# Expert weight loads waited for by twos instead of one by one

## The edit

`load_in_turn` issues up to two block loads and then waits for both (by expert, as each expert has a semaphore of its own), where it issued one and waited for it. Blocks 5 to 11 go as (5,6), (7,8), (9,10), (11), then 12 alone, (13,14), (15,16), (17), (18,19). Nothing else changes.

```diff
                 def load_in_turn(k0, k1):
 
-                    for k in range(k0, k1):
-                        load_blocks(pool, k, k + 1)
-                        n = k + 1 - max(B0[expert_of(k)], EARLY - 1)
-                        pool.wait_ge(d_we[expert_of(k)], 16 * n)
+                    for k in range(k0, k1, 2):
+                        end = min(k + 2, k1)
+                        load_blocks(pool, k, end)
+                        for e in sorted({expert_of(i) for i in range(k, end)}):
+                            n = min(end, B0[e + 1]) - max(B0[e], EARLY - 1)
+                            pool.wait_ge(d_we[e], 16 * n)
```

## The program it belongs to

```python
h = x @ down_w + down_b
topv, topi = jax.lax.top_k(softmax(x @ router_w + router_b - COST_LAMBDA * cost), 2)
gate = softmax(topv)
for k in range(2):
    mask = one_hot(topi[..., k], E)
    acc = 0
    for e, (w1, b1, w2, b2) in enumerate(expert_params):
        hm = h * mask[..., e:e + 1]
        acc = acc + (gelu(gelu(hm) @ w1 + b1) @ w2 + b2)
    out = out + acc * gate[..., k:k + 1]
out = out + 0.1 * (gelu(gelu(h) @ shared_w1 + shared_b1) @ shared_w2 + shared_b2)
out = out @ up_w + up_b + (gelu(x) @ core_w + core_b)
```

## Baseline

| | |
|---|---|
| median of 3 runs | 818.19 us (816.86 to 819.73) |
| profiled execution | 815.18 us |
| its span | 813.5 us |
| TensorE busy | 737.1 us (91%) |
| VectorE, ScalarE, GpSimd busy | 504.3, 357.7, 210.7 us |
| mean granted clock | 0.974 |
| chain that ended last: TensorE / DMA | 20% / 6% of the span |

### Its profile

The page is one execution under the profiler, slowest core; times in us unless marked ns, Lnnn a source line. Parts: engine busy times, 40 slices in busy tenths (PEclk is TensorE's granted clock), DMA queues, the critical chain, the costliest instruction groups (busy, mean ns, idle before and its releaser), DMA issues. The chain is left out here.

```text
span 813.5 us, 14654 instructions
## 1 busy us (share of the span) xinstructions
PE 737.1 (91%) x4969; PEld 651.4 (80%) x4969; DVE 504.3 (62%) x1228; ACT 357.7 (44%) x680; POOL 210.7 (26%) x216
## 2 busy tenths in 40 slices
PE   5967898999999999999999999887898899999998
PEld 1747797887897888888888787776787899999865
DVE  3787757846856656766765765737644354545776
ACT  3733554454445345445445444334443444444411
POOL 1122105325314313422522512012001011260530
PEclk9988999999999999999999999899999999999989
DMA  7739727517617615815825714584356777441243
GB/s 292 261 93 327 241 52 231 171 55 223 204 36 206 199 65 155 259 60 150 242 76 148 239 61 104 127 365 159 121 184 249 277 258 257 158 122 40 72 137 117
DMA packets 77359, 138.18 MB, mean 170 GB/s; under 512 B 11729, under 2 KB 47978, under 8 KB 74354
## 3 DMA queue, kind: packets, MB, share of 16 engines
q1 hardware_dynamic: 59346, 95.18, 36.9%
q0 software_dynamic: 6096, 28.32, 10.1%
q10 hardware_dynamic: 11856, 13.90, 6.0%
HBM read 62.37 MB, written 49.82 MB: 138 GB/s over the span
## 5 line engine op out<-in xcount | busy, mean ns | idle before, releaser
L1089 PE MATMUL ps_pv<-v_rows,att 128*128 128x96 f32 x1024 | 135.8, 278 | 6.9 <-ACT att L621 6.1
L1089 PEld LDWEIGHTS ps_pv<-v_rows,att 128*128 128x128 f32 x1024 | 128.9, 197 | 9.1 <-issue 6.4
L621 ACT ACTIVATE att<-ps_a 128x512 f32<-128x512 f32 x128 | 76.3, 596 | 115.5 <-PE ps_a L1069 115.5
L852 DVE TENSOR_REDUCE rowmax<-ps_s 128x2 f32<-128x512 f32 x128 | 88.2, 690 | 62.0 <-PE ps_s L1041 60.9
L527 POOL TENSOR_TENSOR passage<-half_src,passage 128x512 fp32r<-128x512 f32 x44 | 56.6, 1292 | 168.6 <-ACT passage L627 166.1
L981 PE MATMUL ps_mm<-early,xt_or_ght 128*128 128x512 f32 x172 | 76.4, 444 | 8.5 <-DVE xs L846 2.8
L1499 DVE CAST hid_hi<-hid_f 128x256 fp32r<-128x256 f32 x118 | 35.6, 302 | 72.3 <-ACT hid_f L1427 71.4
L1069 PE MATMUL ps_a<-stacks 100*128 100x256 f32 x256 | 59.9, 316 | 11.5 <-issue 7.1
L169 POOL DMA_INDIRECT slots_scratch<-gh_tok,slot_idx x32 | 32.0, 999 | 143.3 <-DVE slot_idx L161 119.5
L982 PE MATMUL ps_mm<-early,xt_or_ght 128*128 128x512 f32 x172 | 68.7, 400 | 0.0
L983 PE MATMUL ps_mm<-early,xt_or_ght 128*128 128x512 f32 x172 | 68.7, 399 | 0.0
(11 more groups left out here) (360 smaller groups left out, 1827.8 us busy)
## 6 DMA issues: line engine op xcount, KB each, us to landing
split_scratch<-passage SPq DMA_DIRECT2D x44, 512.0 KB, 3.4
stacks<-group_T SPq DMA_DIRECT2D x256, 64.0 KB, 2.1
half_src<-in_e_w SPq DMA_DIRECT2D x40, 256.0 KB, 3.9
ring_late<-split_scratch POOLq DMA_DIRECT2D x9, 1024.0 KB, 5.5
stacks<-group_T ACTq DMA_DIRECT2D x128, 64.0 KB, 2.3
early<-split_scratch POOLq DMA_DIRECT2D x7, 1024.0 KB, 5.0
y_scratch<-gh_tok SPq DMA_DIRECT2D x5, 1280.0 KB
early<-split_scratch SPq DMA_DIRECT2D x6, 1024.0 KB, 12.7
```

The lines of the kernel that those rows point to most:

```text
L621: act.activation(att[:, h % 4, :], b_a[h % 2][:], ACT.Exp).then_inc(a_exp, 1)
L852: dve.tensor_reduce(rowmax[:, (h // HG) % 2, :, h % HG], b_s[h % 2][:].rearrange("p (t k) -> p t k", t=TB), AX.X, ALU.max).then_inc(v_max, 1)
L1089: mm = pe.matmul(b_pv[:, o:o + PVW], att[:, h % 4, k * SEQ + t * P:k * SEQ + (t + 1) * P], v_rows[:, k, h * VW:h * VW + PVW], start=k == 0 ...
```

## Forecast, written ahead of the run

The prediction took one-at-a-time 1 MB weight loads, which TensorE catches up with, as the bound where the change acts. It summed 818.2 - 5.5 (stall and clock) + 2 (token loads) to about 814.8 us, range 811.0 to 819.5.

## On the chip

The edit cost 0.57% of the run time.

With loads by twos the kernel takes 823.93 us (median of 20 runs, 819.56 to 827.76) against 819.18 us before (20 runs, 816.02 to 824.42); the ratio is 1.0057, 95% interval 1.0036 to 1.0078. The profiled execution took 822.97 us, its span is 821.2 us.

The account below looks back on a forecast made before the run.

Parts of the forecast that it names:

- The stall before expert 3 goes, worth 5.5 us: Before expert 3, TensorE's stall for weight loads (3.8 us) and the low clock (1.7 us) nearly all go.
- A pair takes 7.9 us in place of 10.9, and the first of it is not late: Weight loads by twos: a pair takes about 7.9 us, not 10.9; block 5, which expert 2 needs, should not be late.
- Token loads of the short experts give back 2 us in all: From 636 to 641 us, pairs put up to one more megabyte, 2.9 us, beside each token load; 2 us lost in all.
- The clock: After the idle time before expert 3, the clock averages 0.66 over 5 us, costing about 1.7 us on the path.
- The way to slower that was named: Block 5 lands 2.9 us late; token loads and stores of three or four short tiles each wait 2 us more: about 822 us.
- The sum itself: Whole kernel: 818.2 us, less 5.5 us gained, plus 2 us given back, stated as about 814.8 us.

## Looking back

### Why the prediction was wrong

The main cause of the slower time: two 1 MB weight loads in flight hold up the 256 KB stores and token loads of the short experts 4 and 5 for about 8 us each, longer than one of their tiles has (before, the tiles of expert 4 took 4.9 and 5.4 us and those of expert 5 took 6.2 to 7.4 us). With the twos kept for blocks 5 to 11 and taken away from block 13 on, the kernel took 811.51 us (ratio to before 0.989); with the twos from block 13 on alone it took 827.93 us (1.0121); with both it took 823.93 us (1.0057).

- *The stall before expert 3 goes, worth 5.5 us.* Right. The stretch of expert 3 fell from 17.49 to 12.55 us, 4.9 us, both in the full change and with the early twos alone, and the low clock after the stall (0.66) went with it.
- *A pair takes 7.9 us in place of 10.9, and the first of it is not late.* Right. Pairs were issued at 598.06 and 606.12 us, 8.1 us apart, and block 5 landed after 5.05 us, where it took 5.01 us alone.
- *Token loads of the short experts give back 2 us in all.* This step failed, in size and in kind. Expert 4 lost 7.3 us and expert 5 lost 3.5 us, 10.8 us together. The sum charged one further megabyte, 2.9 us, to few transfers, and it had no term at all for the result stores. But the pairs follow each other without a pause (633.46, 642.33 us), and a store beside a pair landed after 7.8 and 7.9 us. As the result tile is a single buffer, each such store set the time of the next tile: the two tiles of expert 4 took 8.8 us each, which is the whole of its loss. ScalarE's waits for stores rose from 2.3 to 13.0 us. In expert 5 it was a token load, 8.33 us beside a pair, that left TensorE idle for 2.4 us.
- *The clock.* The sum counted it only as a gain. The new idle time brought the low clock back. In expert 4 (TensorE busy 1.90 of 6 us, then a granted clock of 0.68 over 647 to 652 us) this ran beside a store that landed later still, so the chain shows no cost. In expert 5 the clock averaged 0.81 over 668 to 675 us after the wait for the token load; the matmuls on the chain took 1.5 us longer there than the same groups at full clock.
- *The way to slower that was named* priced store and token waits at 2 us a tile and came to 822 us, which is near, but partly by luck: its other half, block 5 landing late, did not happen.
- *The sum itself*, 818.2 - 5.5 + 2, is 814.7 and not 814.8 us, which changes nothing.

That the loads merely ran ahead of their old times is not the main cause: with the early twos alone they ran 7.9 us ahead too, and experts 4 and 5 took 38.0 us against 37.4 us before. In expert 5 it may have a part: in the full change a group of three bulk loads, issued from 666.11 us and formerly from 680.40 us, goes out while that expert still runs. The trace puts this part low: the stores of expert 5's first two tiles are issued 16.1 us after the expert's start, against 12.6 us before, which is 3.4 of the 3.5 us, and these tiles end their waits before the group goes out; the last two tiles, beside the group, take 14.0 us against 13.9. What these two would have taken without the group was not tried. Expert 4's 7.3 us has the pairs alone. Nor was a second result tile tried, which would let a tile go on while the store before it is under way. Doubling the pieces of the small transfers to 2 KB changed nothing clear of noise: stores beside a pair still took 7.6 to 9.3 us (825.01 us in all, against 823.93 us with pairs and 1 KB pieces). The Trainium skill's page "DMA: Bandwidth & Descriptors" (Queues, rings and completion order) says that each DMA engine goes round the queues that have work and takes a whole packet of some 9 to 17 descriptors from one before it turns to the next. The trace agrees in part: some 12 pieces of each DMA engine's share of a pair went before the store's first, which fits such a turn, but after that the two queues moved pieces in near equal numbers (40 and 46 in one microsecond), which does not look like turns of that length. Why the first turn was so long was not tried.

### What to carry to other kernels

Before more bulk loads are put in flight, list every small transfer of the same stretch that a later step waits for, and compare its wait behind the whole bulk with the time of the step it must fit into; a single-buffered result tile turns a late store into a stall. Deepen the prefetch only where the load is what ends last (here the blocks of expert 3), and keep single loads where short tiles depend on small transfers. A median landing time over all transfers hides this: over the expert stage the token loads' median stayed at 2.7 us while the longest rose from 5.5 to 8.3 us. It has to be read per stretch.

### What the runs showed of the hardware

- In the full change GpSimd's queue kept the DMA engines all but to itself for about 3 us after a pair began to move (52 to 54 packets and 97.8% or more of the engines' time in each microsecond, from 636 to 639 us), although the store had been issued at 635.12 us. With the early twos alone, the same store was issued 1.4 us after a single load, began to move as that load ended, and landed after 4.9 us in place of 7.8.
- Half as many and twice as large pieces did not bring a small transfer through sooner (7.56 and 8.04 us against 7.83 and 7.88 us).
